# An edge stage whose first layer runs in row quarters and whose second layer runs in column quarters of the array

## What was changed

The first layer keeps one weight `v1` of 128x128, whose 32 rows of each quarter hold the layer, and runs four matmuls of 32 rows and 512 columns a turn, each on its quarter of the transposed ends. The second layer takes `v2` as the weight (32 columns) and the hidden tile as the moving side: four matmuls of 512 columns, each into its 32 partitions of `map_ps`. A ScalarE copy that adds the bias takes this to SBUF (`vt`), four transposes turn it back into `v_ps`, and the copies into `vv` go from there. The bias matmul and its preparation go. The order of the work on TensorE and ScalarE changes; VectorE's loop stays.

```diff
-                def hidden(b, q):
-                    for k in range(GROUP):
-                        last = nc.tensor.matmul(hid_ps[:, q % 2, k * P:(k + 1) * P], v1[:, k, :], xx_t[:, b, q, :],
+                def hidden(b, g):
+                    for k in (2 * g, 2 * g + 1):
+                        rows = slice(32 * k, 32 * k + 32)
+                        last = nc.tensor.matmul(hid_ps[:, k % 2, :], v1[rows, :], xx_t[rows, b, :],
                                                 start=True, stop=True)
                     last.then_inc(s_hid, 1)
-                def maps(q):
-                    for k in range(GROUP):
-                        at = (q * GROUP + k) * 2 * F
-                        last = nc.tensor.matmul(map_ps[:, at:at + 2 * F], hid[:, q % 2, k, :], v2[:, :],
-                                                start=False, stop=True, skip_group_check=True)
+                def maps(g):
+                    for k in (2 * g, 2 * g + 1):
+                        last = nc.tensor.matmul(map_ps[32 * k:32 * k + 32, :], v2[:, :], hid[:, k, :],
+                                                start=True, stop=True)
                     last.then_inc(s_map, 1)
-                def bias():
-                    nc.tensor.matmul(map_ps.rearrange("p (k m) -> p k m", m=2 * F), ones_b[:, :],
-                                     c2_b[:, 3, :].unsqueeze(1).to_broadcast([P, WIDE, 2 * F]), start=True, stop=True)
+                def turn_maps():
+                    for q in range(4):
+                        last = nc.tensor.transpose(v_ps[:, q * P:(q + 1) * P], vt[:, q * P:(q + 1) * P], ident[:, :])
+                    last.then_inc(s_vtp, 1)
...
                 with pe.Fori(0, turns) as i:
                     for b in range(2):
+                        pe.wait_ge(s_xt, i * 2 + (b + 3))
+                        pe.wait_ge(s_relu, i * 8 + (4 * b + 8))
+                        hidden(b, 0)
                         pe.wait_ge(s_hott, i * 2 + (b + 4))
                         pe.wait_ge(s_owne, i * 2 + (b + 3))
                         own_rows(i * 4 + (2 * b + 6), 1 - b)
-                        pe.wait_ge(s_xt, i * 2 + (b + 3))
-                        pe.wait_ge(s_v, i * 2 + (b + 2))
-                        bias()
-                        hidden(b, 0)
+                        pe.wait_ge(s_relu, i * 8 + (4 * b + 10))
+                        pe.wait_ge(s_vt, i * 2 + (b + 2))
                         hidden(b, 1)
-                        for q in range(4):
-                            pe.wait_ge(s_relu, i * 8 + (4 * b + q + 9))
-                            maps(q)
-                            if q < 2:
-                                hidden(b, q + 2)
+                        maps(0)
                         pe.wait_ge(s_full, i * 2 + (b + 4))
                         pe.wait_ge(s_ends, i * 2 + (b + 4))
                         turn_ends(1 - b)
+                        pe.wait_ge(s_relu, i * 8 + (4 * b + 12))
+                        maps(1)
+                        pe.wait_ge(s_vt, i * 2 + (b + 3))
+                        pe.wait_ge(s_v, i * 2 + (b + 2))
+                        turn_maps()
                         pe.wait_ge(s_p2, i * 2 + (b + 1))
...
+                def take_maps():
+                    nc.scalar.activation(vt[:, :], map_ps, ACT.Identity, bias=c2c[:, 0:1]).then_inc(s_vt, 1)
+                def take_v(b):
+                    of = v_ps.rearrange("p (k e f) -> p e k f", e=2, f=F)
                     nc.scalar.copy(vv[:, b, 0:2, :, :], of)
                     nc.scalar.copy(vv[:, b, 2, :, :], of[:, 0, :, :]).then_inc(s_v, 1)
...
                 with act.Fori(0, turns) as i:
                     for b in range(2):
                         nc.scalar.copy(msg[:, b, :, :, 0, :], w[:, b, :, :, :]).then_inc(s_p0, 1)
+                        act.wait_ge(s_hid, i * 4 + (2 * b + 5))
+                        act.wait_ge(s_map, i * 4 + (2 * b + 4))
+                        relu(0)
+                        relu(1)
                         take_own(1 - b)
-                        for q in range(4):
-                            if q == 2:
-                                act.wait_ge(s_r, i * 2 + (b + 1))
-                                nc.scalar.copy(msg[:, b, :, :, 1, :], r[:, :, :, :]).then_inc(s_p1, 1)
-                                take_ends(1 - b)
-                            relu(q)
-                        take_maps(b)
-                        nc.scalar.activation(vsq[:, b, :, :, :], vv[:, b, 0:2, :, :], ACT.Square).then_inc(s_sq2, 1)
+                        take_ends(1 - b)
+                        act.wait_ge(s_hid, i * 4 + (2 * b + 6))
+                        relu(2)
+                        relu(3)
                         act.wait_ge(s_tp, i * 2 + (b + 4))
                         take_turned(1 - b)
+                        act.wait_ge(s_map, i * 4 + (2 * b + 6))
+                        act.wait_ge(s_vtp, i * 2 + (b + 2))
+                        take_maps()
+                        act.wait_ge(s_r, i * 2 + (b + 1))
+                        nc.scalar.copy(msg[:, b, :, :, 1, :], r[:, :, :, :]).then_inc(s_p1, 1)
+                        act.wait_ge(s_vtp, i * 2 + (b + 3))
+                        take_v(b)
+                        square(b)
```

More of the change, by code:

```diff
@@ L273, in gnn @@
         b2r = sbuf(ctx, "b2r", [P, F])
-        v1 = sbuf(ctx, "v1", [P, GROUP, P])
+        v1 = sbuf(ctx, "v1", [P, P])
         v1c = sbuf(ctx, "v1c", [P, 1])
         v2 = sbuf(ctx, "v2", [P, 2 * F])
-        v2r = sbuf(ctx, "v2r", [P, 2, F])
+        c2c = sbuf(ctx, "c2c", [P, 1])
         s_vec = sem("s_vec")
@@ L334, in _ @@
                 nc.vector.memset(w1[:, :, :], 0.0)
-                nc.vector.memset(v1[:, :, :], 0.0)
                 chain(nc.vector.memset(x_nodes[:, :, :], 0.0))
@@ L401, in _ @@
                          (v2[0:HID2, 0:F], V2.rearrange("d h -> h d")),
-                         (v2[HID2:P, F:2 * F], V2.rearrange("d h -> h d")),
-                         (v2r[:, 0, :], c2.partition_broadcast(P)), (v2r[:, 1, :], c2.partition_broadcast(P))]
+                         (v2[HID2:P, F:2 * F], V2.rearrange("d h -> h d"))]
                 for g in range(GROUP):
-                    r, s, d = 2 * F * g, F * g, (GROUP + g) * F
+                    r, d = 2 * F * g, 2 * F * g + F
                     loads += [(w1[r:r + F, g, :], W1l), (w1[r + F:r + 2 * F, g, :], W1r),
-                              (v1[s:s + F, g, 0:HID2], v1t[0:F, :]), (v1[d:d + F, g, 0:HID2], v1t[F:2 * F, :]),
-                              (v1[s:s + F, g, HID2:P], v1t[F:2 * F, :]), (v1[d:d + F, g, HID2:P], v1t[0:F, :])]
+                              (v1[r:r + F, 0:HID2], v1t[0:F, :]), (v1[d:d + F, 0:HID2], v1t[F:2 * F, :]),
+                              (v1[r:r + F, HID2:P], v1t[F:2 * F, :]), (v1[d:d + F, HID2:P], v1t[0:F, :]),
+                              (c2c[r:r + F, :], c2.rearrange("(h o) -> h o", o=1)),
+                              (c2c[d:d + F, :], c2.rearrange("(h o) -> h o", o=1))]
                 act.wait_ge(s_key, 1)
@@ L1130, in gnn @@
         own_inv = sbuf(own, "own_inv", [P, 2, WIDE])
-        xx = sbuf(own, "xx", [P, 2, 4, 2, GROUP, F])
+        xx = sbuf(own, "xx", [P, 2, WIDE, 2, F])
         xs = sbuf(own, "xs", [P, 2, 2, WIDE, F])
-        xx_t = sbuf(own, "xx_t", [P, 2, 4, P])
-        hid = sbuf(own, "hid", [P, 2, GROUP, P])
+        xx_t = sbuf(own, "xx_t", [P, 2, BANK])
+        hid = sbuf(own, "hid", [P, GROUP, BANK])
+        vt = sbuf(own, "vt", [P, BANK])
         vv = sbuf(own, "vv", [P, 2, 3, WIDE, F])
@@ L1143, in gnn @@
         msg = sbuf(own, "msg_m", [P, 2, 2, WIDE, PARTS, F], bf16)
-        c2_part = sbuf(own, "c2_part", [P, 2, 2 * F])
-        c2_b = sbuf(own, "c2_b", [P, 4, 2 * F], bf16)
         own_ps = banks(own, "own_ps", 2)
@@ L1149, in gnn @@
         map_ps = banks(own, "map_ps")[:, 0, :]
+        v_ps = banks(own, "v_ps")[:, 0, :]
         sum_ps = banks(own, "sum_ps_m")[:, 0, :]
+        s_vt, s_vtp = sem("s_vt"), sem("s_vtp")
         s_dl, s_xl = [sem(f"s_dl{b}") for b in range(2)], [sem(f"s_xl{b}") for b in range(2)]
@@ L1157, in gnn @@
         s_ends = sem("s_ends")
-        s_sum, s_add, s_tick, s_d, s_c2 = (sem(n) for n in ("s_sum_m", "s_add_m", "s_tick_m", "s_d_m", "s_c2"))
+        s_sum, s_add, s_tick, s_d = (sem(n) for n in ("s_sum_m", "s_add_m", "s_tick_m", "s_d_m"))
         turns = CHUNKS // 4
@@ L1227, in turn_ends @@
                         last = nc.tensor.transpose(xx_ps[:, q * P:(q + 1) * P],
-                                                   xx[:, b, q, :, :, :].rearrange("p e k f -> p (e k f)"),
-                                                   ident[:, :])
+                                                   xx[:, b, q * GROUP:(q + 1) * GROUP, :, :]
+                                                   .rearrange("p k e f -> p (k e f)"), ident[:, :])
                     last.then_inc(s_tp, 1)
-                def hidden(b, q):
-                    for k in range(GROUP):
```

(164 more changed lines are left out.)

## The computation

```python
def reflection(a, b):
    h = relu(concatenate([a, b], axis=1) @ W1.T + b1)   # 32 -> 64
    return h @ W2.T + b2                                # 64 -> 16
def householder(v):
    vn = v / maximum(norm(v, axis=1, keepdims=True), 1e-12)
    return eye(d)[None] - 2.0 * vn[:, :, None] * vn[:, None, :]
F_s = householder(reflection(xs, xd))
F_d = householder(reflection(xd, xs))
L_sd = -einsum('eki,ekj->eij', F_s, F_d)
msg_s = coef[:, None] * einsum('eij,ej->ei', L_sd, xd)
msg_d = coef[:, None] * einsum('eji,ej->ei', L_sd, xs)
out = x - zeros.at[src].add(msg_s) - zeros.at[dst].add(msg_d)
return relu(out)
```

## Where the time went without the edit

| what | value |
|---|---|
| median of 3 runs | 11306.25 us (11301.1 to 11327.81) |
| the profiled execution, its time and its span | 11309.35 us, span 11307.5 us |
| the edge stage in 8000 to 9000 us: TensorE, VectorE, ScalarE, GpSimd busy | 908.40, 866.60, 517.51, 258.30 of 1000 us |
| TensorE's granted clock in that stretch | 0.80 of full speed |
| ReLU of 128x512 on ScalarE (L1335), mean | 684 ns |
| copy of a message part (L1387), last subtraction (L1537), means | 618 ns, 683 ns |

### Profiler output for the unedited kernel

One profiled execution on the slowest core, in us unless ns is written; L12 is line 12 of the kernel. 1 busy time (PEld: TensorE's weight loads), 2 busy tenths in 40 slices (PEclk: granted clock), 3 DMA queues, 4 the chain that ended last, 5 costly groups with the idle time before them and its releaser, 6 DMA issues. The chain is left out here.

```text
span 11307.5 us, 236842 instructions
## 1 busy us (share of the span) xinstructions
PE 6686.9 (59%) x64948; PEld 6167.1 (55%) x64949; DVE 7582.6 (67%) x13741; ACT 2757.2 (24%) x5362; POOL 3889.2 (34%) x4286
## 2 busy tenths in 40 slices
PE   4960211000666775334743339999999999999654
PEld 3750110000666664334643338888888888888543
DVE  3679998000666782224875558888888888888666
ACT  0000100000222002221001115555555555555100
POOL 0000000773666203664036652222222222222676
PEclk9999555555555555555555558777787778777555
DMA  1034000209777544776456652222222222222233
GB/s 15 0 121 187 0 11 1 7 3 6 223 221 221 148 120 125 228 228 190 120 148 200 200 183 64 64 64 66 64 66 64 65 64 66 65 66 64 73 79 72
DMA packets 878926, 1122.60 MB, mean 99 GB/s; under 512 B 318104, under 2 KB 636952, under 8 KB 878360
## 3 DMA queue, kind: packets, MB, share of 16 engines
q1 hardware_dynamic: 699544, 908.28, 30.3%
q0 software_dynamic: 118144, 213.06, 6.0%
q10 hardware_dynamic: 61184, 0.73, 0.3%
HBM read 820.05 MB, written 301.54 MB: 99 GB/s over the span
## 5 line engine op out<-in xcount | busy, mean ns | idle before, releaser
L1234 PE MATMUL hid_ps<-xx_t,v 128*128 128x128 f32 x9152 | 1512.8, 327 | 0.0
L1234 PEld LDWEIGHTS hid_ps<-xx_t,v 128*128 128x128 f32 x9152 | 1438.2, 239 | 23.4
L1241 PE MATMUL map_ps<-v,hid 128*128 128x32 f32 x9152 | 1280.7, 292 | 237.4 <-ACT hid L1335 220.6
L1241 PEld LDWEIGHTS map_ps<-v,hid 128*128 128x128 f32 x9152 | 1248.4, 215 | 306.2 <-issue 301.7
L901 POOL DMA_INDIRECT end_rows<-msgcf,list_to x568 | 616.0, 1084 | 843.9 <-DVE msgcf L841 745.7
L901 POOL DMA_INDIRECT messages<-msgbf,list_to x568 | 573.9, 1010 | 942.5 <-ACT msgbf L885 852.6
L1335 ACT ACTIVATE hid<-hid_ps,v1c 128x512 f32<-128x512 f32 x1144 | 763.3, 684 | 519.1 <-PE hid_ps L1234 517.0
L1422 POOL TENSOR_TENSOR xs<-end_sb 128x256 f32<-128x256 f32 x286 | 228.5, 799 | 1727.5 <-DVE w L1489 1727.4
L901 POOL DMA_INDIRECT messages<-msgaf,list_to x568 | 614.2, 1081 | 471.7 <-ACT msgaf L885 378.2
L864 PE MATMUL msg_pscf<-parts,hot_tcf 128*128 x4544 | 334.9, 240 | 636.4 <-DVE hot_tcf L815 635.8
L729 POOL DMA_INDIRECT got<-key_rows,list_from x568 | 543.3, 957 | 462.3 <-PEq L725 275.1
(11 more groups left out here) (302 smaller groups left out, 15563.2 us busy)
## 6 DMA issues: line engine op xcount, KB each, us to landing
row_m<-dst_rows SPq DMA_DIRECT2D x578, 256.0 KB, 3.6
rowaf<-src_rows SPq DMA_DIRECT2D x286, 512.0 KB
rowbf<-src_rows SPq DMA_DIRECT2D x286, 512.0 KB
rowcf<-src_rows SPq DMA_DIRECT2D x286, 512.0 KB
msgar<-messages SPq DMA_DIRECT2D x568, 98.0 KB, 2.0
msgbr<-messages SPq DMA_DIRECT2D x568, 98.0 KB, 2.0
messages<-msg_m SPq DMA_DIRECT2D x568, 96.0 KB, 1.7
messages<-zeros SPq DMA_DIRECT2D x98, 512.0 KB, 5.5
```

The lines of the kernel that those rows point to most:

```text
L1234: last = nc.tensor.matmul(hid_ps[:, q % 2, k * P:(k + 1) * P], v1[:, k, :], xx_t[:, b, q, :], start=True, stop=True)
L1241: last = nc.tensor.matmul(map_ps[:, at:at + 2 * F], hid[:, q % 2, k, :], v2[:, :], start=False, stop=True, skip_group_check=True)
```

## Forecast, written ahead of the run

The prediction took VectorE's 12.8 us a turn and a 13 us chain through TensorE as the bounds; with TensorE partly at half clock, turns of about 13.7 us gave 0.5 x 286 = 140 us more, 11440 us, range 11180 to 11720.

## Timing with the edit

Run time went up by 6.4%.

The changed kernel takes 12035.78 us (median of 4 runs, 12030.63 to 12041.4), the kernel before 11303.67 us on the same chip: ratio 1.0644, 95% interval 1.0627 to 1.066. The profiled execution has a span of 12039.6 us. It is slower, as forecast, but by 732 us where 140 were expected, and above the forecast's range.

What follows compares the result with a forecast made beforehand.

Steps and rivals of the forecast that it cites:

- the chain: From one finished message to the next, through TensorE's layers, ScalarE's copies and VectorE's subtraction: 13 us at the full clock.
- The price of a quarter matmul: On TensorE, 0.85 us per 512-column fp32 matmul; eight run one after another cost 6.8 us, about 0.8 us saved a turn.
- a partial overlap: On TensorE, two array quarters overlap in part: chain about 11.5 us; with the clock holding, about 11190 us; chance of faster 0.30.
- A mixed clock: TensorE idles in the chain and partly falls to half clock; long streams there cost up to 6.8 us more.
- VectorE's 0.4 us a turn of waiting: VectorE's only long wait for TensorE; without it, 286 turns would give back about 117 us, all there is to win.

## Looking back

### Why the prediction was wrong

The forecast was slower by 140 us, from turns of the loop of 13.7 us; measured were 732 us and turns of 15.9 us, against 13.2 us before. Direction and kind of cause, an order that ties engines together, were right; the chain was missing its longest piece.

**The main cause.** In the changed kernel ScalarE copies the second message part behind the bias copy, and so behind the copy of the end rows. The finished message releases the stores, the stores the loads, the load of the end rows their copy, this two ReLUs, the last maps, the bias copy, and that the second message part, which the next finished message needs: 10.06 us to the landing and 5.8 us from there, 15.9 us a turn. Moving that copy behind the last maps in the old kernel, with no matmul changed, made it 12024.5 us (one run) against 11263.6, a ratio of 1.068 where the whole change has 1.0644; the clock fell with it, to 0.70. Loading the end rows one turn earlier in the changed kernel, with nothing else moved, brought the ratio to 1.0114.

**Which step failed.** The forecast took the longest chain from one finished message to the next to run through TensorE, from the sums over both layers to the bias copy, the message copy and the subtraction, 13 us. It left out SyncE: the stores, the loads and the copy of the end rows, 10.06 us of the 15.9. The chain that it did name is there, and it set the turn once the end rows were loaded a turn earlier: 13.6 us. That this is so near to the 13.7 forecast is in part luck, as the pairs of matmuls were cheaper and the clock was lower than assumed. The row that was needed lay in the trace of the kernel before, whose timeline reads:

```profile
9002.46 0.68 DVE L1537 TENSOR_TENSOR msg_m<-r,msg_m 128x512 bf16<-128x512 f32 x1
...
9003.38 2.28 SPq L1204 DMA_DIRECT2D messages<-msg_m  x2
...
9010.16 0.85 SPq L1173 DMA_DIRECT2D end_sb<-end_rows  x2
...
9012.64 0.62 ACT L1387 CAST msg_m<-r 128x512 bf16<-128x512 f32 x1 [3.33 <-DVE r L1531]
9013.17 0.40 ACT L1331 COPY xx<-end_sb 128x256 f32<-128x256 f32 x1
```

Already there the load of the end rows was issued 7.0 us after the finished message, and their copy began 10 us after it (9003.14 to 9013.17). It cost nothing, because the second part's copy (9012.64) stood ahead of them and the next message did not depend on them; the wait for that load was 22.4 us in 2000. The change put the copy behind, and the same 10 us became a term of the turn.

**The price of a quarter matmul.** The forecast had 0.85 us for each fp32 matmul of 512 columns at the full clock, one after another, 1.7 us a pair; at half clock that would be 3.4 us. Pairs took 2.08 us (first layer) and 1.92 us (second) at half clock, and 1.13 and 1.05 us at the full clock in the run with matmuls added to keep TensorE busy. So two quarters ran side by side for most of the time; the forecast had that only as an alternative, as a partial overlap. The Trainium skill says on the page "TensorEngine Tiling (Array Packing)", section "Tiling Modes", that different tiles can execute their matmuls in parallel; the trace agrees, with 2.08 us against the estimate of 3.4.

**The clock.** A mixed clock was forecast; it was at half in nearly the whole stage (0.51 to 0.52, was 0.80). Raised to 0.80 by added matmuls, the changed kernel still took 11774.6 us (one run), 1.045 of the kernel before: about three tenths of the loss hung on the clock, not the main part. This share and that of the order overlap, since in the old kernel the order alone also took the clock from 0.80 to 0.70. The Trainium skill's page "TensorE: Matmul & The Clock Gate", section "What's actually happening", states that the lower clock is the default and that activity releases the full one; the trace agrees in direction, 0.51 without and 0.80 with the added matmuls.

**What there was to win.** That VectorE's 0.4 us a turn of waiting was all that could be given back was not contradicted: no variant here was faster than the kernel before. What stays open is whether the quartered layers gain anything in some order. With the copy ahead of the end rows, ReLUs 2 and 3 wait for VectorE's difference, and the longer way through bias copy and transposes closes a second ring (14.5 us a turn, ratio 1.0327); half of the 1.3 us that this turn is longer than before are VectorE's own instructions, which ran longer while GpSimd's additions ran at the same time. With that copy ahead, the loads early and the clock raised to 0.81, 1.8% is lost. With the copy behind and the loads early, 1.1% is lost at a clock of 0.62. An order with the copy between these two places, or the copy behind with early loads and the clock raised, was not tried.

### What to carry to other kernels

When a change moves an operation within an in-order engine, write down what stood ahead of it and what stands there now, and follow each of those to its own releaser, through the DMA queues too: a load that lands late and costs nothing is a term of the loop as soon as something on the loop is queued behind its reader. Look for the closed ring, not for the busiest engine, and test it by moving that one operation in the old kernel. A faster matmul is worth nothing while the ring goes past it.

### What the runs showed of the hardware

- Two fp32 matmuls of 512 columns on two row quarters of the array, or into two column quarters, ran side by side: 1.13 and 1.05 us a pair at the full clock, 2.08 and 1.92 us at half. For as many columns on the whole array, 16 instructions of 128 columns, the kernel before took 1.95 us at the full clock.
- The recorded busy time of TensorE did not tell the granted clock. With the message copy ahead of the end rows and the loads a turn early, the clock was 0.53 at 808 of 1000 us busy; with seven matmuls a turn added to that kernel, 0.81 at 801. At half clock the same work is recorded as busy for longer.
- VectorE and GpSimd instructions were longer where they met. The one-hot of 128x2048 took 1103 ns in the mean before, next to GpSimd's scaling of 1065 ns; in the changed kernel the two no longer overlap and took 747 and 619 ns. There the difference r (VectorE, 128x512) meets GpSimd's addition instead, and took 1007 ns where it was 692, the addition 972 where it was 694.
